# Four key units, then four value units, chunk by chunk from joint first loads

## The edit

The first four key units and the first four value units are no longer made tile by tile but chunk by chunk: for each of the four chunks of the contraction, all four tiles are multiplied. For that, one load per chunk brings the key weights and four context tiles of that chunk side by side; positions and inverse frequencies stand in front of the first load, the norm weights in front of the second. Chunk 0 of the keys is multiplied in plain float32 straight from the loaded data. The splits of these operands are larger pieces by chunk. The angles are made in one part for all twelve tiles. The core's own tile is now the fifth instead of the fourth, and all five step lists are new. The arithmetic is otherwise that of before.

```diff
-OWN = 3
+FIRST = 4
+OWN = 4
 X_TILES = (OWN, KT - 3, KT - 2, KT - 1)
 C_TILES = tuple(i for i in range(KT) if i not in X_TILES)
 LAST = KT - 1
 
 SLOTS = 3
-SLOT = {i: i % SLOTS for i in range(KT)}
-
-
-PROJ = [
-    ("k", 0), ("k", 1), ("v", 0), ("v", 1), ("k", 2), ("k", 3), ("v", 2), ("v", 3), ("q", 0), ("v", 4), ("k", 4),
-    ("k", 5), ("v", 5), ("k", 6), ("k", 7), ("v", 6), ("q", 1), ("k", 8), ("v", 7), ("q", 2), ("v", 8), ("k", 9),
-    ("q", 3), ("k", 10), ("k", 11), ("v", 9), ("v", 10), ("v", 11),
+SLOT = {i: (i - FIRST) % SLOTS for i in range(FIRST, KT)}
+assert C_TILES[:FIRST] == tuple(range(FIRST))
+
+
+PROJ = [("k", i) for i in range(FIRST)] + [("v", i) for i in range(FIRST)] + [
+    ("k", 4), ("v", 4), ("q", 0), ("k", 5), ("v", 5), ("k", 6), ("k", 7), ("v", 6), ("q", 1), ("k", 8), ("v", 7),
+    ("q", 2), ("v", 8), ("k", 9), ("q", 3), ("k", 10), ("k", 11), ("v", 9), ("v", 10), ("v", 11),
 ]
...
-ANGLE_PARTS = (slice(0, 2), slice(2, 6), slice(6, KT))
+ANGLE_PARTS = (slice(0, KT),)
...
+        first_raw = kv_plain[:, :, FIRST * P:KEYS]
+        wk_raw, first_ctx = first_raw[:, :, 0:512], first_raw[:, :, 512:1024]
+        turn_data = kv_plain[:, 0, FIRST * P - KT - HALF:FIRST * P]
+        posi, invf = turn_data[:, 0:KT].bitcast(I32), turn_data[:, KT:KT + HALF]
+        norm_data = kv_plain[:, 1, FIRST * P - 2 * HD:FIRST * P].rearrange("p (k d) -> p k d", k=2)
...
+        ps_first_v, ps_own = [banks[:, j] for j in (2, 3, 6, 7)], ps_p[0]
...
-            return ps_p[PROJ.index((kind, i)) % len(ps_p)]
+            n = PROJ.index((kind, i))
+            if n < FIRST:
+                return ps_p[n]
+            if n == len(PROJ) - 1:
+                return ps_p[-1]
...
-                load_c(0)
+                sp.dma_start(kv_plain[:, 0, FIRST * P - KT - HALF:KEYS], first[:, 0:KT + HALF + 1024])\
+                    .then_inc(first_loaded[0], 16)
+                sp.dma_start(kv_plain[:, 1, FIRST * P - 2 * HD:KEYS], first[:, KT + HALF + 1024:])\
+                    .then_inc(first_loaded[1], 16)
+                for c in range(2, DC):
+                    sp.dma_start(first_raw[:, c], first_more[c - 2]).then_inc(first_loaded[c], 16)
                 for c in range(DC):
-                    sp.dma_start(wraw[0][:, c], wk[:, c]).then_inc(wk_loaded[c], 16)
-                sp.dma_start(posi[:, :], pos).then_inc(const_loaded, 16)
-                sp.dma_start(invf[:, :], inv_freq).then_inc(const_loaded, 16)
-                load_c(1)
-                sp.dma_start(nw[:, :, 0, :], normw).then_inc(nw_loaded, 16)
-                for c in range(DC):
-                    sp.dma_start(wraw[1][:, c], wv[:, c]).then_inc(wv_loaded[c], 16)
-                sp.dma_start(xres[:, :], x[:, 0]).then_inc(x_loaded[0], 16)
+                    if c == 2:
+                        sp.dma_start(xres[:, :], x[:, 0]).then_inc(x_loaded[0], 16)
+                    sp.dma_start(wvraw[:, c], wv[:, c]).then_inc(wv_loaded[c], 16)
                 sp.dma_start(idt[:, :], ident).then_inc(idt_loaded, 16)
-                load_c(2)
+                load_c(4)
                 load_wq(0)
-                load_c(3)
+                load_c(5)
                 sp.dma_start(xring[:, 1], x[:, 1]).then_inc(x_loaded[1], 16)
                 load_wq(1)
                 sp.dma_start(gatew[:, :, :], gate).then_inc(small_loaded, 16)
                 sp.dma_start(ebias[:, :], expert_bias).then_inc(small_loaded, 16)
                 sp.dma_start(earlier[:, :, :], before).then_inc(small_loaded, 16)
-                load_c(4)
-
                 sp.wait_ge(x_turned, 1)
                 sp.dma_start(xring[:, 0], x[:, 2]).then_inc(x_loaded[2], 16)
-                load_c(5)
                 load_c(6)
+                load_c(7)
                 load_wq(2)
-                load_c(7)
                 sp.wait_ge(x_turned, 2)
                 sp.dma_start(xring[:, 1], x[:, 3]).then_inc(x_loaded[3], 16)
...
                 def first_keys():
 
-                    ps, weights = bank("k", 0), wkv[:, 0]
-                    high, low = st[:, SLOT[0], 0], st[:, SLOT[0], 1]
-                    pe.wait_ge(st_high, 1)
-                    for c in range(DC):
+                    weights = wkv[:, 0]
+                    pe.wait_ge(first_loaded[0], 16)
+                    for t in range(FIRST):
+                        pe.matmul(ps_p[t], first_ctx[:, 0, t * P:(t + 1) * P], wk_raw[:, 0], start=True, stop=False)
+                    for c in range(1, DC):
+                        high, low = first_st[:, c, 0], first_st[:, c, 1]
+                        pe.wait_ge(first_high, c + 1)
                         pe.wait_ge(w_high, c + 1)
-                        pe.matmul(ps, high[:, c], weights[:, 0, c], start=(c == 0), stop=False)
-                    pe.wait_ge(st_low, 1)
-                    for c in range(DC):
-                        pe.matmul(ps, low[:, c], weights[:, 0, c], start=False, stop=False)
-                        pe.wait_ge(w_low, c + 1)
-                        mm = pe.matmul(ps, high[:, c], weights[:, 1, c], start=False, stop=(c == DC - 1))
-                    mm.then_inc(unit_mm, 1)
+                        for t in range(FIRST):
+                            pe.matmul(ps_p[t], high[:, t], weights[:, 0, c], start=False, stop=False)
+                        pe.wait_ge(first_low, c + 1)
+                        if c < DC - 1:
+                            for t in range(FIRST):
+                                pe.matmul(ps_p[t], low[:, t], weights[:, 0, c], start=False, stop=False)
+                            pe.wait_ge(w_low, c + 1)
+                            for t in range(FIRST):
+                                pe.matmul(ps_p[t], high[:, t], weights[:, 1, c], start=False, stop=False)
+                            continue
+                        for t in range(FIRST):
+                            pe.matmul(ps_p[t], low[:, t], weights[:, 0, c], start=False, stop=False)
+                            pe.wait_ge(w_low, c + 1)
+                            pe.matmul(ps_p[t], high[:, t], weights[:, 1, c], start=False, stop=True).then_inc(unit_mm, 1)
+
+                def first_values(c):
+
+                    weights = wkv[:, 1]
+                    high, low, last = first_st[:, c, 0], first_st[:, c, 1], c == DC - 1
+                    pe.wait_ge(w_high, DC + c + 1)
+                    pe.wait_ge(first_low, c + 1)
+                    for t in range(FIRST):
+                        pe.matmul(ps_first_v[t], high[:, t], weights[:, 0, c], start=(c == 0), stop=False)
+                    if not last:
+                        for t in range(FIRST):
+                            pe.matmul(ps_first_v[t], low[:, t], weights[:, 0, c], start=False, stop=False)
+                    pe.wait_ge(wv_low[c % 2], c // 2 + 1)
+                    for t in range(FIRST):
+                        if last:
+                            pe.matmul(ps_first_v[t], low[:, t], weights[:, 0, c], start=False, stop=False)
+                        mm = pe.matmul(ps_first_v[t], high[:, t], weights[:, 1, c], start=False, stop=last)
+                        if last:
+                            mm.then_inc(v_mm, 1)
...
-                    (project, "k", 1), (project, "v", 0), (project, "v", 1), (turn_x, 0), (project, "k", 2),
-                    (project, "k", 3), (project, "v", 2), (turn_x, 1), (turn, "k", 0), (turn, "k", 1),
-                    (project, "v", 3), (project, "q", 0), (project, "v", 4), (project, "k", 4), (project, "k", 5),
-                    (project, "v", 5), (project, "k", 6), (turn, "k", 2), (project, "k", 7), (turn, "k", 3),
...
+                    (first_values, 0), (first_values, 1), (turn_x, 0), (first_values, 2), (turn, "k", 0),
+                    (first_values, 3), (turn, "k", 1), (project, "k", 4), (project, "v", 4), (project, "q", 0),
+                    (turn, "k", 2), (project, "k", 5), (turn, "k", 3), (project, "v", 5), (project, "k", 6),
+                    (turn_x, 1), (turn, "k", 4), (project, "k", 7), (turn, "q", 0), (project, "v", 6), (maxima, 0, 0),
...
+                def first_parts(c):
+                    act.wait_ge(first_loaded[c], 16)
+                    copy(first_st[:, c, 0].rearrange("p t k -> p (t k)"), first_ctx[:, c]).then_inc(first_high, 1)
+                    copy(wkv[:, 0, 0, c], wk_raw[:, c]).then_inc(w_high, 1)
...
-                    (high, 0), (key_weights_high, 0), (key_weights_high, 1), (key_weights_high, 2),
-                    (key_weights_high, 3), (high, 1), (value_weights_high, 0), (value_weights_high, 1),
-                    (value_weights_high, 2), (value_weights_high, 3), (squares, "k", 0), (sines, 0),
-                    (squares, "k", 1), (normed, "k", 0), (high, 2), (normed, "k", 1), (value_high, 0), (high, 3),
...
+                    (first_parts, 0), (first_parts, 1), (first_parts, 2), (first_parts, 3), (value_weights_high, 0),
```

(132 more changed lines are left out.)

127 lines of the change are left out of this document (41 added, 86 removed).

## The computation

```python
x = x + _L0_xattn_ref(_layernorm(x), ctx_2048, Wq, Wk, Wv, Wo, q_norm_w, k_norm_w, pos_BxS2, itok_BxS_4096_4607)

q = (draft_hidden @ Wq.T).reshape(bsz, draft_len, H, HD)
q = _rms_norm(q, q_norm_w).transpose(0, 2, 1, 3)
kv_in = jnp.concatenate([context_hidden, draft_hidden], axis=1)
k = (kv_in @ Wk.T).reshape(bsz, total_len, KVH, HD)
v = (kv_in @ Wv.T).reshape(bsz, total_len, KVH, HD).transpose(0, 2, 1, 3)
k = _rms_norm(k, k_norm_w).transpose(0, 2, 1, 3)
q = _rope(q, draft_position_ids)
k = _rope(k, full_position_ids)
...
scores = jnp.einsum('bhqd,bhkd->bhqk', q, k) * SCALE
probs = jax.nn.softmax(scores, axis=-1)
attn = jnp.einsum('bhqk,bhkd->bhqd', probs, v)
return attn.transpose(0, 2, 1, 3).reshape(bsz, draft_len, H * HD) @ Wo.T

x = x + _L0_ffn_ref(_layernorm(x), gate_w, w1, w2, w3, sw1, sw2, sw3, expert_bias)
```

## The kernel as it stood

| | before |
|---|---|
| time, median of 3 runs | 235.63 us (235.2 to 236.06) |
| span of the profiled execution, slowest core | 234.1 us |
| TensorE busy | 223.8 us, 96% of the span |
| VectorE busy | 175.4 us, 75% |
| ScalarE busy | 150.4 us, 64% |
| GpSimd busy | 148.3 us, 63% |

### One profiled run, no edit

One profiled execution on the slowest core, in us unless ns is written; L12 is line 12 of the kernel. 1 busy time (PEld: TensorE's weight loads), 2 busy tenths in 40 slices (PEclk: granted clock), 3 DMA queues, 4 the chain that ended last, 5 costly groups with the idle time before them and its releaser, 6 DMA issues.

```text
span 234.1 us, 3529 instructions; the slowest of 8 cores (229.7 to 234.1 us)
## 1 busy us (share of the span) xinstructions
PE 223.8 (96%) x1016; PEld 167.1 (71%) x1016; DVE 175.4 (75%) x305; ACT 150.4 (64%) x428; POOL 148.3 (63%) x154
## 2 busy tenths in 40 slices
PE   7499989999999999999999999999999999999995
PEld 4276776888676858877878776777677767678663
DVE  1475899946959896898799899979994587383422
ACT  3555965686865867776765865594668968464440
POOL 1055979935976876662978799589658999410000
PEclk9889999999999999999999999999999999999999
DMA  6999610730050000000999999966999870000001
GB/s 97 314 150 352 217 45 5 222 90 0 3 169 11 0 3 0 0 0 20 279 278 263 152 161 169 180 188 81 162 153 206 194 123 7 0 0 3 0 1 45
DMA packets 6914, 25.41 MB, mean 109 GB/s; under 512 B 1392, under 2 KB 2032, under 8 KB 4976
## 3 DMA queue, kind: packets, MB, share of 16 engines
q1 hardware_dynamic: 5744, 16.54, 24.4%
q0 software_dynamic: 1152, 8.65, 23.6%
HBM read 33.58 MB, written 0.26 MB: 145 GB/s over the span
## 4 chain that ended last, share of the span: by engine, by line
PE 81%; DVE 6%; DMA 5%; SPq 3%; issue 2%; POOL 1%; ACT 1%; DVEq 0%; ACTq 0%; POOLq 0%
PE banks L507 7%; PE banks L511 7%; PE banks L514 7%; PE banks L498 6%; DMA xres<-in_x 5%; PE banks L574 5%; PE banks L646 4%; PE banks L682 4%; PE banks L630 4%; PE banks L647 4%; PE banks L603 4%; PE banks L599 4%; PE banks L601 4%; PE banks L785 4%; PE banks L545 3%
## 5 line engine op out<-in xcount | busy, mean ns | idle before, releaser
L1171 POOL TENSOR_TENSOR work<-work_plain,work 128x512 fp32r<-128x512 f32 x48 | 61.6, 1294 | 19.6 <-ACT work L990 13.5
L987 ACT ACTIVATE work_plain<-banks 128x512 f32<-128x512 f32 x48 | 28.9, 601 | 26.3 <-DVE banks L1395 23.6
L1322 DVE TENSOR_REDUCE mx<-banks 128x1 f32<-128x512 f32 (+1 forms) x48 | 31.7, 684 | 5.0 <-PE banks L574 5.0
L990 ACT ACTIVATE work<-banks 128x512 fp32r<-128x512 f32 x48 | 28.9, 603 | 0.0
L1104 POOL TENSOR_TENSOR work_plain<-work_plain 128x512 f32<-128x512 f32 x16 | 23.6, 1477 | 7.4 <-issue 5.1
L1388 DVE TENSOR_TENSOR banks<-banks,work_plain 128x512 f32<-128x512 f32 x39 | 27.0, 691 | 1.5 <-ACT work_plain L987 1.2
L507 PE MATMUL banks<-work 128*128 128x512 f32 x92 | 26.7, 407 | 0.5 <-ACT work L862 0.5
L511 PE MATMUL banks<-work 128*128 128x512 f32 x92 | 25.2, 390 | 0.0
L514 PE MATMUL banks<-work 128*128 128x512 f32 x92 | 25.1, 390 | 0.0
L1095 POOL TENSOR_TENSOR rr<-sse,mhalf 128x4 f32<-128x4 f32 x16 | 17.9, 1123 | 10.6 <-ACT sse L908 10.6
L905 ACT ACTIVATE work_plain<-banks 128x128 f32<-128x128 f32 x64 | 17.0, 291 | 11.8 <-PE banks L498 7.2
(11 more groups left out here) (167 smaller groups left out, 495.8 us busy)
## 6 DMA issues: line engine op xcount, KB each, us to landing
kv<-in_wexp POOLq DMA_DIRECT2D x5, 1088.0 KB, 17.2
work_plain<-in_wq SPq DMA_DIRECT2D x4, 1024.0 KB, 9.0
work_plain<-in_wo SPq DMA_DIRECT2D x4, 1024.0 KB, 11.9
q_plain<-in_ctxt SPq DMA_DIRECT2D x8, 256.0 KB, 3.1
work_plain<-in_sw SPq DMA_DIRECT2D x1, 1536.0 KB, 12.5
work<-in_wexp POOLq DMA_DIRECT2D x1, 1088.0 KB, 15.6
kv_plain<-in_wk SPq DMA_DIRECT2D x4, 256.0 KB, 7.2
kv_plain<-in_wv SPq DMA_DIRECT2D x4, 256.0 KB, 6.7
```

The costliest lines, as they stand in the source:

```text
L987: act.activation(p[:, s % RING], ps_s[s % RING], ACT.Exp, scale=SCALE).then_inc(p_done, 1)
L990: act.activation(ph[:, s % RING], ps_s[s % RING], ACT.Exp, scale=SCALE).then_inc(ph_done, 1)
L1171: pool.tensor_tensor(pl[:, s % RING], p[:, s % RING], ph[:, s % RING].bitcast(F32), ALU.subtract)\
L1322: dve.tensor_reduce(mx[:, g % 2, heads[0]:heads[1], c:c + 1].rearrange("p h a -> p (h a)"), ps_m[max_bank(j)][:, 0:count * n].rearrange("p ...
```

## Measured

Change in run time: +6.4%.

The changed kernel takes 250.78 us (median of 4, 250.53 to 250.89), the kernel before 235.58 us; the ratio is 1.064, with a 95% interval of 1.062 to 1.066. It is slower by 15 us.

The account below looks back on a forecast made before the run. The prediction took TensorE, gapless from about 34 us, as the bound: about 4 us back from the first wait and clock loss, 0.7 us lost to plain matmuls, some 3.5 us net, giving 232.0 us, range 229.6 to 235.2.

Parts of the forecast that it names:

- Only the stretch before 34 us can give time back: TensorE is busy without a gap from about 34 us; the stretch before holds 6.8 us of losses in all.
- The first load lands at 5.5 to 6.5 us: At the start, the 563 KB load lands as the warm-up ends, returning nearly all of TensorE's 3.03 us wait.
- The plain matmuls cost 3.43 us: Four plain chunk-0 key matmuls cost 3.43 us where twelve split ones take about 2.7 us: 0.7 us lost.
- Most of the clock loss before 15 us, 1.7 us in the sum, comes back: Six microseconds at granted clock 0.72 in 9 to 15 us lose about 1.7 us; most should return.
- The idle 1.8 us stay, since VectorE is full: TensorE's waits in 15 to 34 us for turning first keys and own tile stay about as long: 1.8 us.
- the single set of angles: On VectorE, one set of angles in place of three saves only small fixed costs.
- The net gain of 3.5 us: Over the whole kernel, the change saves some 3.5 us net; faster was given 0.77.
- The strongest way to the other side: First load at 8 us, plain matmuls half speed, norms and rotations some 4 us later: near 238 us; slower 0.14.

## Looking back

### Why the prediction was wrong

**Main cause.** The schedule got faster, and the clock got slower. In each of ten executions of the changed kernel at least one pair of cores had a mean granted TensorE clock of about 0.88. In the two that were profiled the clock of all cores fell from 1.00 to 0.81 between 10 and 15 us and came back between 171 and 175 us. In one and the same execution, cores that kept 1.00 took 227.0 to 229.6 us and cores that fell took 247.0 to 249.0 us: 17 to 22 us. The gain to set against it is 3 to 5 us, by executions of three close variants in which no core fell (230.9 to 232.9 us, against 235.6 and 236.2 us for the kernel before beside them). Of the kernel before, none of 24 executions took over 236.94 us.

**"Only the stretch before 34 us can give time back."** This is the step that failed. It took the 200 us after it, in which TensorE is busy nearly without a gap, for a constant. Time that is wholly TensorE's is the time that a clock can lengthen: four matmuls of a key unit went from 0.91 to 1.05 us, a query unit from 3.43 to 4.20 us. The sum had a term for the clock in 9 to 15 us and none for the rest.

**The first load lands at 5.5 to 6.5 us.** It landed at 6.36 us on the profiled kernel's slowest core, and TensorE waited 0.52 us after its warm-up in place of 3.03 us. This held there; over the eight cores the load landed between 4.4 and 7.2 us.

**The plain matmuls cost 3.43 us.** On four of the eight cores they cost 3.59 to 3.70 us, close to that. On three they cost 4.29 to 4.45 us and on the slowest 5.77 us, since there they began at the half clock: on the slowest their weight loads follow each other every 0.85 us until 9.96 us and every 0.43 us at the end. That core's nine warm-up matmuls had taken 4.21 us, 0.47 us each, where split ones of the same shape took 0.23 us each at 12 to 15 us. The Trainium skill ("TensorE: Matmul & The Clock Gate", "What's actually happening") has 1.2 GHz as the state after idleness, and these durations agree. With twenty warm-up matmuls and the first plain one held back to 8.2 to 9.3 us, they took 3.59 to 3.67 us on all eight cores.

**Most of the clock loss before 15 us, 1.7 us in the sum, comes back.** This term bought nothing by itself. The kernel before with twenty warm-up matmuls has a clock of 1.00 in 9 to 15 us and takes 235.88 us, where it took 235.59 us with nine. TensorE idles 2.22 us in 15 to 34 us in place of 1.76 us, waiting longer for the engines behind it.

**The idle 1.8 us stay, since VectorE is full.** They did not stay. With the chunk-0 matmuls of the changed kernel split like the others, in an execution at full clock, TensorE idled 0.41 us in 15 to 34 us (1.76 before), and VectorE had 13.91 us of work in 34 to 50 us (15.24 before). The term that was too small is the single set of angles, which was to save only small fixed costs: its VectorE instructions took 13.6 us in three parts and 8.4 us in one, 5.2 us less, while VectorE's whole busy time fell from 175.4 to 169.9 us.

**The net gain of 3.5 us.** No execution of the changed kernel shows it. Close variants come near it where no core fell: without warm-up 232.0 us, with chunk 0 split 232.6 and 232.9 us (ratio 0.988, 0.986 to 0.990), against a forecast of 232.0. That is partly luck, since the terms behind it were off in both directions: VectorE gave more than was reckoned, the clock before 15 us less, and the variant with chunk 0 split has no plain matmuls to pay for.

**The strongest way to the other side** was a late first load and a half clock, ending at 238 us. The side was right and the way was wrong: the load was on time, the half clock met the plain matmuls on some cores only, and the loss came from a level of the clock that no row of the kernel before shows.

**What lets the clock fall.** The changed kernel with one more wait, which held the first matmul back to 8.0 to 9.0 us and let TensorE pause, had no core fall in three of four executions, which took 234.3 to 234.5 us. With that pause filled by warm-up matmuls, on another chip, all of five executions fell. The kernel before with its pause filled never fell (0 of 40 pairs), and with its first unit made plain as well, on the other chip, it fell in four of five executions. On one chip, with twenty warm-up matmuls each, the new order fell in 15 of 20 pairs with plain float32 matmuls at its head and in 5 of 16 without. So both the new order and the plain matmuls bring the fall, while what the pause does is likely but not shown on one chip. That the reason is the current drawn, as the limiter in the Trainium skill ("TensorE: Matmul & The Clock Gate", "Seeing it yourself") would have it, is only argued.

### What to carry to other kernels

Where TensorE is busy without a gap for most of the span, look at the span and the granted clock of every core before anything else: here two groups of cores with the same program and 20 us between them were a matter of the clock, not of the schedule. A wait of a few us at the head can be worth its price: the new start bought 3 to 5 us and lost 15 to the clock, and with one added wait it kept some 1 us and rarely fell. Test a change of the start on several executions and count the cores that fall, since one execution says little.

### What the runs showed of the hardware

- The lower clock comes to pairs of neighbouring cores together, each pair on its own: cores 4 and 5 at 0.88 while 6 and 7 kept 1.00.
- In the profiled executions the fall came between 10 and 16 us. In that of the changed kernel beside the first result, 0.81 ended between 172 and 174 us on all eight cores, with TensorE busy on both sides.
- All eight cores ran dense matmuls at a granted clock of 1.00 from 21 to 210 us in the profiled execution of the kernel before, so the load of that stretch by itself does not bring the fall.
- The clock column reads 1.00 until the first change on record. On the slowest core of the changed kernel the records of the plain matmuls, 0.85 us apart in 6.4 to 10 us and 0.43 us apart later, show the half clock there; durations tell what the column does not.
